# First layer: the inverse root of the head norms moved from ScalarE to VectorE, in three parts over three steps, and the layer norms taken five steps earlier

### Which function is being tuned?

```python
def _rms_norm(x, w, eps=1e-6):                 # x: one head of 16 features
    d = x.shape[-1]
    rms = jnp.linalg.norm(x, axis=-1, keepdims=True) * d ** (-0.5)
    return w * (x / (rms + eps))
...
k, q, v = to_heads(k), to_heads(q), to_heads(v)   # 8 images, 16 heads, 257 tokens, 16 features
q = q * cos + _rotate_half(q) * sin
k = k * cos + _rotate_half(k) * sin
q = _rms_norm(q, q_norm_w)
k = _rms_norm(k, k_norm_w)
scores = jnp.einsum('bhtd,bhsd->bhts', q, k) / jnp.sqrt(jnp.float32(D))
att = softmax(where(causal, -inf, scores))
y = jnp.einsum('bhts,bhsd->bhtd', att, v)
...
h = h + _L0_attn_ref(_layernorm(h, axis=-1), ...)
h = h + _L0_ffn_ref(_layernorm(h, axis=-1), ...)  # second attention layer, then the experts
```

### What does the change do?

The square root on ScalarE and its two tiles in SBUF go. In their place VectorE takes an inverse square root from the bits of the mean square and refines it in three Newton rounds, the first two at step -15 (root1), the third at -14 together with the reciprocal of root plus epsilon (root2); mean and tmp lie in a shared PSUM bank, so root1 and root2 are uses of the bank rotation. The scaling stands one step later (-13), now one multiplication; the rotation on GpSimd (cos, turn, add), kturn and qturn are one step later too, v three. The first layer's layer norms are at -26 and -25 instead of -21 and -20. In VectorE's step the norms come ahead of the score maxima, and the first layer's residual addition comes last and three steps later; in GpSimd's step the inverse roots of the layer norms come ahead of the mask.

```diff
+ROUNDS = 3
+LINKS = 3 * ROUNDS + 6
+ROOT_BITS = float(0x5f3759df)
...
 AT = (
-    dict(stat=-21, norm=-20, tokens=-19, kq0=-18, kq1=-17, cos=-17, turn=-16, sums=-16, v=-15, add=-15, root=-15,
-         scale=-14, kturn=-13, qturn=-12, column=-11, vb=-3, kcb=-2, maxima=-2, mx=-1, ec=2,
-         out0=10, out1=11, on=12, proj=13),
+    dict(stat=-26, norm=-25, tokens=-19, kq0=-18, kq1=-17, cos=-16, turn=-15, sums=-16, root1=-15, root2=-14, v=-12, add=-14,
+         scale=-13, kturn=-12, qturn=-11, column=-11, vb=-3, kcb=-2, maxima=-2, mx=-1, ec=2,
+         out0=10, out1=11, on=12, proj=16),
...
 CLASS_AT = (
-    dict(stat=-34, norm=-33, tokens=-32, k=-31, sums=-31, root=-31, v=-30, scale=-30, kturn=-28, on=-13, proj=-12),
+    dict(stat=-34, norm=-33, tokens=-32, k=-31, sums=-31, root1=-31, root2=-31, v=-30, scale=-30, kturn=-28, on=-13, proj=-12),
 MOVED = dict(stat={0: -24, 1: -22}, norm={0: -23, 1: -21}, tokens={0: -22, 1: -18}, kq0={0: -21, 1: -17},
-             kq1={0: -20, 1: -16}, cos={0: -20, 1: -13}, turn={0: -20, 1: -12}, add={0: -19, 1: -11}, sums={0: -19},
-             root={0: -19}, v={0: -19, 1: -13}, scale={0: -16}, kturn={0: -15}, qturn={0: -14}, column={0: -13},
+             kq1={0: -20, 1: -16}, cos={0: -20, 1: -13}, turn={0: -20, 1: -12}, add={0: -19, 1: -11}, sums={0: -19}, root1={0: -18}, root2={0: -17},
+             v={0: -19, 1: -13}, scale={0: -16}, kturn={0: -15}, qturn={0: -14}, column={0: -13},
...
-LATE = ("proj", "out0", "kturn", "qp", "on", "mx", "cq")
+LATE = ("proj", "out0", "kturn", "qp", "on", "mx", "cq", "root1", "root2")
...
+            pe.wait_ge(chain, LINKS * CHAIN[n] + LINKS)
...
-                after(act, chain, 8 * CHAIN[n] - 7)
+                after(act, chain, LINKS * (CHAIN[n] - 1) + 1)
-
-        def act_root(act, n):
-
-            act.wait_ge(chain, 8 * CHAIN[n] + 2)
-            v = (slice(0, B), slice(0, HEADS)) if is_class(n) else (slice(0, P), slice(0, 64))
-            act.activation(root0[v], msq[v], ACT.Sqrt).then_inc(sqrts, 1)
...
-                for n in who(s, "root"):
-                    act_root(act, n)
...
         def dve_sums(dve, n):
 
             v, squares, x, o = chain_of(n)
-            k = 8 * CHAIN[n]
             dve.wait_ge(*taken("k" if is_class(n) else "kq1", n))
+            if not is_class(n):
+                dve.wait_ge(chain, LINKS * CHAIN[n])
             dve.tensor_reduce(ss[v], squares.rearrange("p (h d) -> p h d", d=D), AX, ALU.add).then_inc(chain, 1)
+
+        def root_tiles(n, kind):
+
+            (p, f), squares, x, o = chain_of(n)
+            mean, tmp = (spot(kind, n)[p, 64 * m:64 * m + f.stop] for m in range(2))
+            return ss[p, f], root0[p, f], mean, tmp
+
+        def dve_round(dve, k, root, mean, tmp):
+
+            dve.wait_ge(chain, k)
+            dve.scalar_tensor_tensor(tmp, root, -0.5, mean, ALU.mult, ALU.mult).then_inc(chain, 1)
             dve.wait_ge(chain, k + 1)
-            dve.tensor_scalar(msq[v], ss[v], 1.0 / D, 1e-30, ALU.mult, ALU.max).then_inc(chain, 1)
+            dve.tensor_tensor(tmp, tmp, root, ALU.mult).then_inc(chain, 1)
+            dve.wait_ge(chain, k + 2)
+
+        def dve_root_first(dve, n):
+
+            total, root, mean, tmp = root_tiles(n, "root1")
+            k = LINKS * CHAIN[n]
+            after(dve, *given("root1", n))
+            dve.sem_inc(b_full[USE["root1", n][0]], 1)
+            dve.wait_ge(chain, k + 1)
+            dve.tensor_scalar(mean, total, 1.0 / D, 1e-30, ALU.mult, ALU.max).then_inc(chain, 1)
+            dve.wait_ge(chain, k + 2)
+            dve.tensor_scalar(root.bitcast(I32), mean.bitcast(I32), -0.5, ROOT_BITS, ALU.mult, ALU.add).then_inc(chain, 1)
+            for m in range(ROUNDS - 1):
+                dve_round(dve, k + 3 * m + 3, root, mean, tmp)
+                e = dve.scalar_tensor_tensor(root, tmp, 1.5, root, ALU.add, ALU.mult)
+                if m < ROUNDS - 2:
+                    e.then_inc(chain, 1)
+            e.then_inc(b_done[USE["root1", n][0]], 1)
+
+        def dve_root_last(dve, n):
+
+            total, root, mean, tmp = root_tiles(n, "root2")
+            k = LINKS * CHAIN[n] + 3 * ROUNDS - 1
+            after(dve, *given("root2", n))
+            dve.sem_inc(b_full[USE["root2", n][0]], 1)
+            dve.wait_ge(*taken("root1", n))
+            dve.tensor_scalar(mean, total, 1.0 / D, 1e-30, ALU.mult, ALU.max).then_inc(chain, 1)
+            dve_round(dve, k + 1, root, mean, tmp)
+            dve.scalar_tensor_tensor(root, tmp, 1.5, root, ALU.add, ALU.mult).then_inc(chain, 1)
+            dve.wait_ge(chain, k + 4)
+            dve.tensor_tensor(tmp, mean, root, ALU.mult).then_inc(chain, 1)
+            dve.wait_ge(chain, k + 5)
+            dve.tensor_scalar(tmp, tmp, 1e-6, None, ALU.add).then_inc(chain, 1)
+            dve.wait_ge(chain, k + 6)
+            dve.reciprocal(total, tmp).then_inc(b_done[USE["root2", n][0]], 1)
 
         def dve_scale(dve, n):
 
             v, squares, x, o = chain_of(n)
-            k = 8 * CHAIN[n]
-            dve.wait_ge(sqrts, CHAIN[n] + 1)
-            dve.reciprocal(tmp[v], root0[v]).then_inc(chain, 1)
-            dve.wait_ge(chain, k + 3)
-            dve.tensor_tensor(tmp[v], tmp[v], msq[v], ALU.mult).then_inc(chain, 1)
-            dve.wait_ge(chain, k + 4)
-            dve.tensor_tensor(tmp[v], tmp[v], root0[v], ALU.add).then_inc(chain, 1)
-            dve.wait_ge(chain, k + 5)
-            dve.tensor_scalar(tmp[v], tmp[v], 0.5, 1e-6, ALU.mult, ALU.add).then_inc(chain, 1)
-            dve.wait_ge(chain, k + 6)
-            dve.reciprocal(ss[v], tmp[v]).then_inc(chain, 1)
-            dve.wait_ge(chain, k + 7)
+            dve.wait_ge(*taken("root2", n))
             if not is_class(n):
                 dve.wait_ge(rope, 4 * n + 4)
             by_head = lambda t: t.rearrange("p (h d) -> p h d", d=D)
...
+                for n in who(s, "normx"):
+                    dve_norm_x(dve, n)
+                for n in who(s, "norm"):
+                    dve_norm(dve, n)
+                for n in who(s, "norm3"):
+                    dve_second_out(dve, n)
                 dve_max(dve, s)
                 for n in who(s, "proj"):
-                    dve_add(dve, n)
+                    if layer_of(n) == 1 or is_class(n) or s >= BANKS_UNTIL:
+                        dve_add(dve, n)
                 for n in who(s, "out0"):
                     dve_out(dve, n, "out0")
                 for n in who(s, "cq"):
                     dve_class_query_max(dve, n)
                 for n in who(s, "maxima"):
                     dve_maxima(dve, n)
-                for n in who(s, "normx"):
-                    dve_norm_x(dve, n)
-                for n in who(s, "norm"):
-                    dve_norm(dve, n)
                 for n in who(s, "statx"):
                     dve_stat_x(dve, n)
                 for n in who(s, "stat"):
                     dve_stat(dve, n)
-                for n in who(s, "norm3"):
-                    dve_second_out(dve, n)
                 for n in who(s, "stat3"):
                     dve_second(dve, n)
                 for n in who(s, "scale"):
                     dve_scale(dve, n)
                 for n in who(s, "sums"):
                     dve_sums(dve, n)
+                for n in who(s, "root1"):
+                    dve_root_first(dve, n)
+                for n in who(s, "root2"):
+                    dve_root_last(dve, n)
+                for n in who(s, "proj"):
+                    if layer_of(n) == 0 and not is_class(n) and s < BANKS_UNTIL:
+                        dve_add(dve, n)
                 if s == CLASS_AT[0]["norm"]:
                     dve_scales(dve)
...
             for s in range(FIRST, LAST):
-                pool_mask(pool, s - 1)
-                for n in who(s, "res"):
-                    pool_residual(pool, n)
                 for n in who(s, "normx"):
                     root(pool, NORMX[n], ve2, mv2, rstd2, mvsx, rootsx)
                 for n in who(s, "norm"):
                     root(pool, NORM[n], ve, mv, rstd, mvs, roots)
                 for n in who(s, "norm3"):
                     root(pool, SECOND[n], ve3, mv3, rstd3, r_mv, r_rstd)
+                pool_mask(pool, s - 1)
+                for n in who(s, "res"):
+                    pool_residual(pool, n)
                 if s == CLASS_AT[0]["norm"]:
                     pool_clear(pool)
                 for n in who(s, "add"):
```

More of the change, by code:

```diff
@@ L354, in bass_vit_tower @@
         ss = sb("ss", [P, 64], F32, att)
-        msq = sb("msq", [P, 64], F32, att)
         root0 = sb("root0", [P, 64], F32, att)
-        tmp = sb("tmp", [P, 64], F32, att)
         KM = [sb(f"KM{n}", [P, 2, 2, T], F32, att) for n in range(3)]
@@ L442, in bass_vit_tower @@
         statsx = sem("statsx"); mvsx = sem("mvsx"); rootsx = sem("rootsx"); normedx = sem("normedx"); affined = sem("affined")
-        ckm = sem("ckm"); scales = sem("scales"); rope = sem("rope"); chain = sem("chain"); sqrts = sem("sqrts")
```

(5 more changed lines are left out.)

### Where does the old version spend its time?

One profiled execution on the slowest core, in us unless ns is written; L12 is line 12 of the kernel. 1 busy time (PEld: TensorE's weight loads), 2 busy tenths in 40 slices (PEclk: granted clock), 3 DMA queues, 4 the chain that ended last, 5 costly groups with the idle time before them and its releaser, 6 DMA issues.

```text
span 949.3 us, 19094 instructions
## 1 busy us (share of the span) xinstructions
PE 735.5 (77%) x7092; PEld 538.4 (57%) x7093; DVE 489.9 (52%) x1532; ACT 330.9 (35%) x525; POOL 365.3 (38%) x492
## 2 busy tenths in 40 slices
PE   0047558879779878888988998998873399999996
PEld 0046235456456556665655665665443388888885
DVE  8994465465565575563465454445124343334342
ACT  0001224455355354434534444433320233333330
POOL 6684254254354254461342543513113112222221
PEclk9999787789899799999999999999795599999999
DMA  3116700000000000000000000000008911111110
GB/s 110 56 28 154 250 2 1 1 2 1 2 1 2 1 2 2 2 1 1 2 1 24 24 2 23 24 2 24 23 23 277 370 48 52 51 50 45 39 49 0
DMA packets 31780, 41.99 MB, mean 44 GB/s; under 512 B 14003, under 2 KB 22732, under 8 KB 31440
## 3 DMA queue, kind: packets, MB, share of 16 engines
q1 hardware_dynamic: 26544, 29.29, 9.3%
q0 software_dynamic: 3072, 8.42, 3.0%
q10 hardware_dynamic: 2080, 3.15, 1.1%
HBM read 31.90 MB, written 9.99 MB: 44 GB/s over the span
## 4 chain that ended last, share of the span: by engine, by line
PE 61%; DVE 21%; DMA 7%; issue 6%; POOL 2%; ACT 2%; DVEq 0%; POOLq 0%; ACTq 0%
PE psT L804 10%; PE psB L835 7%; PE psT L992 6%; PE psB L1006 5%; DMA rows<-x_rows,idx 4%; PE psB L808 4%; PE psB L829 4%; PE psB L717 3%; PE psB L886 3%; DMA out<-rows 3%; PE psT L695 2%; DVE SJ L1390 2%; DVE NM L1394 2%; PE psB L705 2%; PE psT L815 2%
## 5 line engine op out<-in xcount | busy, mean ns | idle before, releaser
L804 PE MATMUL psT<-QF,KM 32*128 32x257 f32 (+2 forms) x1024 | 154.5, 392 | 22.5 <-ACT PT L1156 9.3
L1394 DVE TENSOR_REDUCE NM<-psB 128x2 f32<-128x512 f32 x128 | 82.5, 687 | 113.6 <-PE psB L808 113.4
L808 PE MATMUL psB<-KM,QF 32*128 32x256 f32 (+1 forms) x984 | 138.7, 401 | 1.5 <-DVE NM L1390 1.5
L804 PEld LDWEIGHTS psT<-QF,KM 32*128 32x128 f32 x1024 | 81.8, 194 | 62.2 <-issue 37.0
L1390 DVE CUSTOM_DVE_ANT_0 SJ<-psB,tableb 128x129 bf16<-128x129 f32 x236 | 70.5, 356 | 87.0 <-PE psB L808 86.4
L1158 ACT ACTIVATE PT<-psT 128x1028 f32<-128x1028 f32 x64 | 65.9, 1029 | 85.1 <-PE psT L815 78.7
L992 PE MATMUL psT<-xT,rows 128*128 128x128 f32 x768 | 92.9, 281 | 0.0
L992 PEld LDWEIGHTS psT<-xT,rows 128*128 128x128 f32 x768 | 89.9, 196 | 1.0
L1610 DVE TENSOR_SCALAR rows<-psT,b1t 128x128 f32<-128x128 f32 x192 | 54.1, 345 | 66.6 <-PE psT L992 66.6
L1006 PE MATMUL psB<-w,rows 128*128 x384 | 86.7, 380 | 0.0
L808 PEld LDWEIGHTS psB<-KM,QF 32*128 32x128 f32 x984 | 81.9, 191 | 4.1 <-DVE NM L1390 2.3
(11 more groups left out here) (334 smaller groups left out, 1437.7 us busy)
## 6 DMA issues: line engine op xcount, KB each, us to landing
w<-in_w SPq DMA_DIRECT2D x8, 1024.0 KB, 11.8
w1a<-in_w SPq DMA_DIRECT2D x8, 512.0 KB, 7.2
w1b<-in_w SPq DMA_DIRECT2D x8, 512.0 KB, 13.6
x_rows<-rows SPq DMA_DIRECT2D x7, 513.0 KB, 3.9
x_lane<-xs_sb ACTq DMA_DIRECT2D x32, 64.0 KB, 2.0
rows<-x_lane SPq DMA_DIRECT2D x32, 64.0 KB, 2.4
wqkv<-in_wqkv SPq DMA_DIRECT2D x2, 768.0 KB, 4.7
x_rows<-rows ACTq DMA_DIRECT2D x2, 513.0 KB, 9.3
```

The lines of the kernel that those rows point to most:

```text
L804: pe.matmul(score_t_ps(n, h, i), key_of(n, h, slice(1 + i * P, 1 + (i + 1) * P)), query_of(n, h, slice(q0, T)), start=True, stop=False, sk ...
L808: mm = pe.matmul(score_ps(s, m, h, i), query_of(m, h, slice(1 + i * P, 1 + (i + 1) * P)), key_of(m, h, slice(0, 1 + (i + 1) * P) if layer_ ...
L1394: e = dve.tensor_reduce(NM[n % 2][:, :, c:c + 1], score_bank(s, h).rearrange("p (j q) -> p j q", j=2), AX, ALU.max)
```

### How fast was the old version?

| | before |
|---|---|
| timed, median of 3 (lowest to highest) | 954.11 us (952.45 to 960.22) |
| the profiled execution's own time | 951.22 us |
| its span, first to last instruction | 949.3 us |
| mean granted TensorE clock | 0.921 of full speed |
| TensorE matmul busy | 735.5 us, 77% of the span |
| VectorE busy | 489.9 us, 52% |
| ScalarE busy | 330.9 us, 35% |
| GpSimd busy | 365.3 us, 38% |
| chain that ended last, by engine | PE 61%, DVE 21%, DMA 7%, issue 6%, POOL 2%, ACT 2% |

### What was predicted before the run?

TensorE and what it waits for were taken as the bound: about 20 of 31.1 us idle saved plus 8 us by a higher clock, so 954 less 28 is 926 us, between 908 and 945 us.

### Did it help?

The kernel now needs 0.54% less time.

The changed kernel takes 949.81 us (median of 20 runs, 943.66 to 956.01), the kernel before 953.33 us (20 runs, 949.81 to 963.93). The ratio is 0.9946, with a 95% interval of 0.9925 to 0.9966: about 5 us faster by this ratio (3.5 us by the two medians), where 28 us were forecast, and outside the range of 908 to 945 us.

The account below looks back on a forecast made before the run.

Parts of the forecast that it names:

- What bounds the stage: Steady first layer: TensorE and its waits bound it, 31.1 us idle: 12.1 for yb, 12.3 for hn, 6.7 for an exponential.
- The root chain: VectorE, each job: 15 small operations for six, about 4 us more, holding up score maxima; a third of the gain lost.
- The norm five steps sooner: First layer: layer norm done five steps ahead of the turn needing it, touching TensorE's 12.3 us wait for hn.
- The rival named: VectorE: root1 and root2 delay the maxima, two new 2 to 3 us waits per job; about 965 us; slower by over 1%: 0.09.
- 20 us of waits: Steady first layer: about 20 us saved of TensorE's 31.1 us idle time.
- 8 us of clock: TensorE, first layer: with fewer gaps the granted clock rises from 0.88, put at 8 us, an estimate.

### Why was the prediction wrong?

**What bounds the stage: right.** TensorE and its three waits were named as the bound of the first layer: those for the scaled keys and queries (yb), for the layer norm (hn) and for an exponential. With these down from 31.1 to 1.2 us in 172 to 350 us, the first 40 steps of the softmax, two heads each, took 154.0 us instead of 175.0.

**The root chain: right in kind, and cheap.** The forecast was 15 small VectorE operations for six, at up to 0.46 us each, with a third of the gain given back. With two of their tiles in PSUM each took 0.22 to 0.23 us, the reciprocal 0.56, the same in every job (rows of VectorE's groups in 120 to 420 us: busy time, mean ns of one, idle time before):

```profile
L1379 DVE SCALAR_TENSOR_TENSOR root<-psB,root 128x64 f32<-128x64 f32 x10 | 2.2, 224 | 0.3
L1399 DVE RECIPROCAL ss<-psT 128x64 f32<-128x64 f32 x5 | 2.8, 557 | 0.2
```

With the chain alone put into the kernel before, it took 945.3 us, 1.1% less, although TensorE's waits for VectorE's score maxima between 120 and 430 us rose from 9.1 to 23.8 us; with one of its three rounds left out of the changed kernel the time stayed at 949.1 us.

**The norm five steps sooner, counted as 12.3 us saved and nothing paid: this step failed.** It looked at when hn is needed and not at what stands behind the norm in VectorE's queue. (The norm now stands six steps ahead of the turn that needs it; five is how far it was moved.) The change put the norm ahead of the score maxima, and at a step (8n-25, n being the job and eight steps one job) in which VectorE of the kernel before had 0.6 us of idle time: scores are ready, and VectorE waits 1.26 us for GpSimd's inverse root and then writes hn for 1.3 us before it takes the maxima. TensorE, which needs the maxima read before it can reuse the score banks, waits instead. That is the main cause of the small gain: the wait for the maxima between 120 and 430 us rose from 9.1 to 37.2 us, about half of it by the place of the norms, as with the norms behind the maxima 22.5 us were left. This is shown by runs: the same kernel with the norms one step sooner, in a step in which VectorE idles 3.2 to 4.0 us for scores, took 933.4 us instead of 949.8; with the norms behind the maxima it took 934.5 us. Both lie within the range that was forecast. Without the root chain the order and the early step together made the kernel before slower, 964.4 us, while the order alone, at the old step with 2.3 to 3.7 us of idle time, made it faster, 938.6 us; but in the slower of these two one half of each norm was also held up for 2.42 us beside an operation of GpSimd, so that this pair does not show the idle time as the only cause.

**The start of the layer, left out of the sum: missed.** The forecast counted only the steady stretch. Between 120 and 172 us TensorE waits 12.6 us for the maxima where it waited 4.2 us, with single waits of 4.1 and 5.3 us, each behind a norm that VectorE made ahead of the maxima. The second of these norms began beside an operation of GpSimd and took 2.42 us for one half. The first exponential came at 171.0 us instead of 160.2; with the norms behind the maxima it came at 163.4 us. Not all of these 7.6 us is the place of the norms: with one root round less, the same order and the same two waits, it came at 165.8 us. There the granted clock between 145 and 160 us was 0.75, where the changed kernel had 0.50 of full speed, the lower of the two levels, and four matmuls that took 1.98 us there took 3.78 us in it. That run was in the end no faster, so how much of the whole time the start is worth is not shown. Of the other 3.2 us, 1 us is the class token's root, which is now 15 operations of 0.16 to 0.24 us instead of six and a step on ScalarE, and 1.9 us stood already ahead of the first norm, where all runs of changed kernels lie 1.4 to 2.0 us behind the one profile of before; that part is not settled.

**The rival named: the right wait, and half of its cause.** The forecast's strongest case against itself was that the root chain would hold up the maxima, for 965 us. The chain alone did raise the wait for the maxima to 23.8 us, but with a net gain, 945.3 us. What took the gain of the whole change back was the norm ahead of the maxima, which the rival did not name.

**The two terms of the forecast, 20 us of waits and 8 us of clock.** They can be set beside the first 40 steps, in which TensorE makes about the same matmuls in each kernel (1412 to 1420 in the records):

| first 40 steps | us | matmuls busy | TensorE idle | granted clock |
|---|---|---|---|---|
| kernel before | 175.0 | 145.4 | 29.6 | 0.87 |
| changed kernel | 154.0 | 135.5 | 18.4 | 0.93 |
| its norms one step sooner | 145.1 | 134.7 | 10.4 | 0.93 |
| its norms behind the maxima | 140.8 | 128.2 | 12.6 | 0.98 |

The matmuls took 9.8 us less at the higher clock, so the term for the clock was about right. Of the idle time 11.2 us went where 20 were forecast; with the norms one step sooner 19.2 us went. So the term that was too large is the one for the waits, by what the norms held up. That is 7 of the 28 us; the rest of the gain was lost ahead of step 0 and behind step 40, which the forecast both put at nothing.

What stays open: behind step 40, which the forecast left as it was, the changed kernel gives 5 us back (369.9 us to the last exponential instead of 364.7), with the norms one step sooner 3.6 us (368.3 us), and with the norms behind the maxima 13.5 us (378.2 us), when it comes to the second layer 31 us ahead. No run was made on that, and the cause stays open.

### What carries over to other kernels?

Where every engine works through its pieces in a fixed order, a piece that is moved ahead of another is paid by whoever waits for that other, unless the engine would have idled there: read not only the wait that goes, but how long the engine idles just ahead of the spot where the piece is put. A table of that idle time by step showed here where a round trip to another engine costs little; one step sooner was worth 16 us. Look also at what other engines do in that step, as the same norm took up to 2.42 us beside GpSimd. Parts that each gain alone (the root chain 1.1%, the norms ahead of the maxima at their old step 1.7%) need not add up: together with the earlier norms they gave 0.5%. And the start of a pipeline belongs into the sum.

### What did the hardware show beside it?

The norm of 128x256 on VectorE took 0.41 us by itself, but 2.35 us in the changed kernel where it began 0.13 us after a multiplication of GpSimd, and it ended with that:

```profile
240.59 2.34 POOL L1709 TENSOR_TENSOR ya<-ya,yb 128x1024 f32<-128x1024 f32 x1
240.72 2.35 DVE L1335 TENSOR_SCALAR rows<-rows,mv,rstd 128x256 f32<-128x256 f32 x1
```

The Trainium skill, "SBUF — State Buffer", section "Who interferes with whom", says that `tensor_scalar` can take a port pair that VectorE shares with GpSimd, and that the one which comes second is blocked until the first has ended; this row agrees, with 2.35 us beside 0.41. The small steps of the square root before, with all tiles in SBUF, vary in the same way: the mean square of 128x64 took 0.20 us in the one job where GpSimd was idle, and 0.45 to 1.28 us in the seven where it began beside a running operation of GpSimd. With mean and tmp in PSUM the operations of the new chain stayed at 0.22 to 0.23 us (the reciprocal at 0.56), though 80 of the 120 ran while GpSimd worked. Where such a blocked norm stands ahead of the maxima, TensorE pays for it too: in the changed kernel the row above, a norm for the class tokens of the second layer, is followed by this wait of TensorE for the score maxima (NM):

```profile
244.57 0.48 PE L805 MATMUL psT<-QF,KM 32*128 32x256 f32 x2 [3.40 <-DVE NM L1419]
```
